# Cross-attention with a routed FFN: a reordered end of the attention, own buffers for copied weights, routed sums on GpSimd, 37 unread transposes

## What was changed

- Attention's end: the normalised values of the last batch are computed, and projected, ahead of the places of batch 1; the last batch's maxima and the differences for the exponentials come ahead of its indices, in a tile of their own (`less`).
- 37 transposes of the identity into a bank that nobody reads stand between the last attention work on TensorE.
- All five copied weight sets have buffers of their own (one of them over `x_sb` and `xn`), and are fetched without a wait.
- `take_y` of a step comes one step later, and ahead of `split_x`.
- The weighted sums of the routed rows move from VectorE to GpSimd, over whole tiles, and are stored in two halves.
- The splitting of weights goes in two column ranges; the input plus output bias is formed after the first split; small constants are formed earlier.

```diff
+        x_mem = sb("x_mem", [P, 2, T, D])
+        x_sb, xn = x_mem[:, 0, :, :], x_mem[:, 1, :, :]
+        w_last = nc.alloc_sbuf_tensor_at("w_last", [P, 2, HID + HID // P * D], F32R, offset=x_at)
-        w_dyn = sb("w_dyn", [P, 2, 2, HID + CW], F32R)
+        w_dyn = sb("w_dyn", [P, DYN - 3, 2, HID + CW], F32R)
...
-            sp.wait_ge(out_ready, RT)
-            sp.dma_start(out_t[:, 0:RT, :], y_out[:, 0:RT, :]).then_inc(stored, 16)
+            for h in range(2):
+                sp.wait_ge(out_ready, h + 1)
+                sp.dma_start(out_t[:, RT // 2 * h:RT // 2 * (h + 1), :], y_out[:, RT // 2 * h:RT // 2 * (h + 1), :]).then_inc(stored, 16)
...
-                pool.tensor_scalar(w_hl[:, e, 0, :], w_raw[:, e, 1, :], 1.0, 1.0, ALU.mult, ALU.mult).then_inc(whi_ready[e], 1)
-                pool.wait_ge(whi_ready[e], 1)
-                pool.tensor_tensor(w_hl[:, e, 1, :], w_raw[:, e, 1, :], w_hl[:, e, 0, :].bitcast(F32),
-                                   ALU.subtract).then_inc(wlo_ready[e], 1)
+                for c in (slice(0, HID), slice(HID, HID + CW)):
+                    pool.tensor_scalar(w_hl[:, e, 0, c], w_raw[:, e, 1, c], 1.0, 1.0, ALU.mult, ALU.mult).then_inc(whi_ready[e], 1)
+                for k, c in enumerate((slice(0, HID), slice(HID, HID + CW))):
+                    pool.wait_ge(whi_ready[e], k + 1)
+                    pool.tensor_tensor(w_hl[:, e, 1, c], w_raw[:, e, 1, c], w_hl[:, e, 0, c].bitcast(F32),
+                                       ALU.subtract).then_inc(wlo_ready[e], 1)
...
-                if i >= 4:
-                    pool.wait_ge(down_done, 2 * first_step(E + i - 4) + 2)
...
-            for i in range(min(4, DYN)):
+            for i in range(DYN):
                 dynamic_weights(i)
...
-                if n >= E and n + 4 - E < DYN:
-                    dynamic_weights(n + 4 - E)
+            pool.wait_ge(share_ready, 1)
+            pool.wait_ge(ld_first, 16)
+            def weighted(rows, k):
+                link(pool.tensor_tensor(rows, rows, share[:, 0:RT, k:k + 1].to_broadcast([P, RT, D]), ALU.mult))
+            weighted(y_first, 0)
+            link(pool.tensor_tensor(x1[:, 0:RT, :], x1[:, 0:RT, :], y_first, ALU.add))
+            pool.wait_ge(ld_second, 16)
+            weighted(y_second, 1)
+            for h in range(2):
+                t = slice(RT // 2 * h, RT // 2 * (h + 1))
+                pool.tensor_tensor(y_out[:, t, :], x1[:, t, :], y_second[:, t, :], ALU.add).then_inc(out_ready, 1)
...
-            act.activation(gate[:], cand[:], ACT.Exp).then_inc(gate_exp_done, 1)
+            act.activation(gate[:, :, 0, :], less[:, :, 0, :], ACT.Exp).then_inc(gate_exp_done, 1)
+            act.activation(gate[:, :, 1, 0:TOP], less[:, :, 1, 0:TOP], ACT.Exp).then_inc(gate_exp_done, 1)
...
             choose(1)
+            normed_values(3)
             places(1)
             second_norm(2)
-            normed_values(3)
             residual(3)
...
-            choose(3)
-            link(dve.tensor_tensor(cand[:, :, 1, 1:2], cand[:, :, 1, 1:2], cand[:, :, 1, 0:1], ALU.subtract))
-            link(dve.tensor_tensor(cand[:, :, 0, :], cand[:, :, 0, :], cand[:, :, 1, 0:1].to_broadcast([P, T, E]), ALU.subtract))
-            dve.tensor_tensor(cand[:, :, 1, 0:1], cand[:, :, 1, 0:1], cand[:, :, 1, 0:1], ALU.subtract).then_inc(cand_less, 1)
+            largest(3)
+            link(dve.tensor_tensor(less[:, :, 0, :], cand[:, :, 0, :], cand[:, :, 1, 0:1].to_broadcast([P, T, E]), ALU.subtract))
+            dve.tensor_tensor(less[:, :, 1, 0:TOP], cand[:, :, 1, 0:TOP], cand[:, :, 1, 0:1].to_broadcast([P, T, TOP]), ALU.subtract).then_inc(cand_less, 1)
+            indices(3)
...
+                    if j % 2 == 1 and st >= 2:
+                        take_y(st - 2)
                     if j % 2 == 1 and 0 <= st + 3 - LEAD < NB:
                         split_x(st + 3 - LEAD)
-                    if j % 2 == 1 and st >= 1:
-                        take_y(st - 1)
-            combine()
-            bias_y(len(STEPS) - 1)
-            take_y(len(STEPS) - 1)
+            bias_y(last)
+            take_y(last - 1)
+            take_y(last)
...
+            def idle_turns(n):
+                for _ in range(n):
+                    pe.transpose(bank[3][:, 0:P], ident[:], ident[:])
+            idle_turns(16)
             ranks(1)
+            project(3)
             turn_x2(2)
+            idle_turns(8)
             gates(2)
-            project(3)
             ranks(2)
+            idle_turns(10)
             turn_x2(3)
+            idle_turns(3)
             gates(3)
```

More of the change, by code:

```diff
@@ L81, in build @@
         bank = [stack.enter_context(nc.psum_tensor(f"bank{i}", [P, 512], F32)) for i in range(8)]
-        x_sb = sb("x_sb", [P, T, D])
+        x_at = (nc.sbuf_base + 31) // 32 * 32
+        x_mem = sb("x_mem", [P, 2, T, D])
+        x_sb, xn = x_mem[:, 0, :, :], x_mem[:, 1, :, :]
+        w_last = nc.alloc_sbuf_tensor_at("w_last", [P, 2, HID + HID // P * D], F32R, offset=x_at)
         ctx_sb = sb("ctx_sb", [P, KEYS // P, D])
@@ L131, in build @@
         rstd1 = sb("rstd1", [P, T])
-        xn = sb("xn", [P, T, D])
         xnT = sb("xnT", [P, NH, HT])
@@ L160, in build @@
         place = sb("place", [P, RT, TOP], U32)
+        less = sb("less", [P, T, 2, E])
         gate = sb("gate", [P, T, 2, E])
@@ L257, in build @@
         ld_first, ld_second = sem("ld_first"), sem("ld_second")
-        out_step, out_ready = sem("out_step"), sem("out_ready")
+        out_ready = sem("out_ready")
         x_t = x.rearrange("b (t p) d -> p (b t) d", p=P)
@@ L275, in w_of @@
         def w_of(n, which):
-            return w_hl[:, n, which, :] if n < E else (w_dyn, w_dyn2)[(n - E) % 4 // 2][:, (n - E) % 2, which, :]
+            if n < E:
+                return w_hl[:, n, which, :]
+            if n == NB - 1:
+                return w_last[:, which, :]
+            return w_dyn2[:, n - E, which, :] if n - E < 2 else w_dyn[:, n - E - 2, which, :]
         def weights_of(st, which):
@@ L363, in _ @@
             sp.dma_start(y_second, y_slots[CAP:2 * CAP].rearrange("(t p) d -> p t d", p=P)).then_inc(ld_second, 16)
-            sp.wait_ge(out_ready, RT)
-            sp.dma_start(out_t[:, 0:RT, :], y_out[:, 0:RT, :]).then_inc(stored, 16)
+            for h in range(2):
+                sp.wait_ge(out_ready, h + 1)
+                sp.dma_start(out_t[:, RT // 2 * h:RT // 2 * (h + 1), :], y_out[:, RT // 2 * h:RT // 2 * (h + 1), :]).then_inc(stored, 16)
             sp.wait_ge(y_summed, TB * E)
             sp.dma_start(out_t[:, RT:T, :], x1[:, RT:T, :]).then_inc(stored_last, 16)
-            sp.wait_ge(stored, 16)
+            sp.wait_ge(stored, 32)
             sp.wait_ge(stored_last, 16)
@@ L409, in _ @@
             link(own_ones(1))
+            link(own_ones(1 + GH))
             pool.wait_ge(var1, 1)
@@ L412, in _ @@
             pool.wait_ge(rstd1_ready, 1)
-            link(own_ones(1 + GH))
             pool.wait_ge(ld_mask, 16)
@@ L446, in _ @@
             pool.wait_ge(v_filled, fills)
[L447 to L452, removed]
             pool.memset(blank[:], 0.0).then_inc(blank_ready, 1)
@@ L462, in _, with residual_input @@
             pool.memset(ones[:], 1.0).then_inc(tri_ready, 1)
+            def residual_input(h):
+                pool.wait_ge(ld_bo, 16)
+                pool.wait_ge(ld_x[h], 16)
+                t = slice(h * TH, (h + 1) * TH)
+                pool.tensor_tensor(xb[:, t, :], x_sb[:, t, :],
+                                   bo_bc[:].unsqueeze(1).to_broadcast([P, TH, D]), ALU.add).then_inc(xb_ready, 1)
             def split_weights(e):
                 pool.wait_ge(ld_w[e], 32)
-                pool.tensor_scalar(w_hl[:, e, 0, :], w_raw[:, e, 1, :], 1.0, 1.0, ALU.mult, ALU.mult).then_inc(whi_ready[e], 1)
-                pool.wait_ge(whi_ready[e], 1)
-                pool.tensor_tensor(w_hl[:, e, 1, :], w_raw[:, e, 1, :], w_hl[:, e, 0, :].bitcast(F32),
-                                   ALU.subtract).then_inc(wlo_ready[e], 1)
+                for c in (slice(0, HID), slice(HID, HID + CW)):
[4 more added lines that the diff above has]
+                                       ALU.subtract).then_inc(wlo_ready[e], 1)
             def second_rstd(b):
@@ L483, in send @@
                                                 x2n[:, t, k, :], None).then_inc(sent, 16)
-            for e in range(4):
+            split_weights(0)
+            residual_input(0)
+            residual_input(1)
+            for e in range(1, 4):
                 split_weights(e)
@@ L508, in _ @@
             for e in range(E):
-                pool.wait_ge(wlo_ready[e], 1)
-            for i in range(min(4, DYN)):
+                pool.wait_ge(wlo_ready[e], 2)
+            for i in range(DYN):
                 dynamic_weights(i)
@@ L681, in first_norm @@
                     normalise(xn, x_sb, mv1, rstd1, t).then_inc(xn_ready, 1)
+            dve.wait_ge(index_ready, 6)
```

(21 more changed lines are left out.)

## What the kernel has to compute

```python
x = x + attention(layernorm(x), ctx, key_mask)     # 16 heads of 8, 4 batches: 256 queries, 64 keys each
n = layernorm(x)                                   # 1024 tokens of 128 features
p = softmax(n @ Wg + bg)                           # 8 experts
_, top = top_k(p, 2)
mask = one_hot(top, 8).sum(-2)
sel = p * mask
sel = sel / (sel.sum(-1, keepdims=True) + 1e-8)
h = gelu(einsum('bsf,efh->bseh', n, W1) + b1)      # hidden 512
y = einsum('bseh,ehf->bsef', h, W2) + b2
x = x + einsum('bsef,bse->bsf', y, sel)
```

## Baseline

| what | value |
|---|---|
| time, median of 3 (lowest, highest) | 186.71 us (185.74, 186.94) |
| profiled execution: its own time, its span | 184.96 us, 183.1 us |
| busy TensorE, VectorE, ScalarE, GpSimd | 137.3, 124.7, 91.2, 92.5 us |
| mean granted TensorE clock | 0.902 |
| granted clock at 64 to 73, 73 to 84, 84 to 139.1 us | 0.77, 0.57, 1.00 |
| granted clock at 139.1 to 146, 146 to 152, 152 to 175 us | 0.85, 0.60, 1.00 |
| a routed step, from one down matmul group to the next (127.13, 131.14, 135.14 us in the chain of waits) | 4.0 us |
| six matmuls of 128x128 by 128x256 in the chain, behind others | 0.68 to 0.71 us |
| `combine` on VectorE, in the chain | 175.91 to 179.05 us |
| store of the routed rows, issue to landing | 2.8 us |

### Its profile

How to read it: one execution, slowest core, us unless ns; L and a number is a source line. 1 busy time by engine, 2 the same in 40 slices (tenths; PEclk the granted TensorE clock), 3 DMA queues, 4 the chain that set the end, 5 groups by cost and what they waited for, 6 DMA issues and landing times.

```text
span 183.1 us, 2683 instructions
## 1 busy us (share of the span) xinstructions
PE 137.3 (75%) x835; PEld 115.9 (63%) x835; DVE 124.7 (68%) x315; ACT 91.2 (50%) x203; POOL 92.5 (51%) x110
## 2 busy tenths in 40 slices
PE   4889269989798943898948788888884198887621
PEld 3554147567577632797848688788884198886520
DVE  4789868698899876426977967777665044456773
ACT  3269145665545230169636656676564047676300
POOL 7689999960532866489831044455555014640000
PEclk9999855999999995559999999999999759999995
DMA  4306999990000101018389800000010500006003
GB/s 136 100 0 110 281 341 338 342 309 27 2 0 0 48 30 44 15 44 204 77 268 402 347 21 29 22 23 23 30 33 8 229 0 4 0 0 170 2 4 115
DMA packets 19255, 19.13 MB, mean 104 GB/s; under 512 B 1937, under 2 KB 17084, under 8 KB 18602
## 3 DMA queue, kind: packets, MB, share of 16 engines
q1 hardware_dynamic: 16818, 11.57, 22.2%
q0 software_dynamic: 2048, 7.24, 11.4%
q10 hardware_dynamic: 376, 0.16, 0.3%
HBM read 7.82 MB, written 6.42 MB: 78 GB/s over the span
## 4 chain that ended last, share of the span: by engine, by line
PE 44%; DVE 34%; issue 12%; ACT 5%; DMA 2%; POOL 1%; DVEq 1%; POOLq 0%
PE bank L1232 18%; DVE k_blk L941 8%; PE bank L1218 8%; PE bank L1005 4%; DVE sumT L743 4%; DVE nmax L727 3%; PE bank L1199 3%; DMA x_sb<-in_x 2%; DVE x L923 2%; ACT q_st L559 2%; PE bank L1016 1%; PE bank L1066 1%; PE bank L1056 1%; PE bank L1187 1%; DVE stats L661 1%
## 5 line engine op out<-in xcount | busy, mean ns | idle before, releaser
L515 POOL DMA_INDIRECT y_slots<-y_rows,probs_mem x26 | 25.6, 984 | 40.3 <-DVE y_rows L917 36.3
L1232 PE MATMUL bank<-k_blk,w_hl 128*128 128x256 f32 x192 | 29.9, 292 | 12.3 <-DVE k_blk L941 12.3
L630 ACT ACTIVATE bank<-bank,bias_cols 128x256 f32<-128x256 f32 x64 | 26.0, 448 | 20.1 <-PE bank L1218 20.1
L1232 PEld LDWEIGHTS bank<-k_blk,w_hl 128*128 128x128 f32 x192 | 24.6, 188 | 15.7 <-issue 13.4
L941 DVE TENSOR_TENSOR k_blk<-bank,k_blk 128x512 fp32r<-128x512 f32 x42 | 28.6, 680 | 4.2 <-ACT k_blk L635 4.2
L635 ACT CAST k_blk<-bank 128x512 fp32r<-128x512 f32 x42 | 25.2, 602 | 0.0
L469 POOL TENSOR_TENSOR w_hl<-w_raw,w_hl 128x1024 fp32r<-128x1024 f32 x8 | 19.0, 2379 | 0.7
L1218 PE MATMUL bank<-x_hi,w_hl 128*128 128x256 f32 x64 | 16.6, 326 | 0.0
L917 DVE COPY y_rows<-bank 128x256 f32<-128x256 f32 x13 | 5.5, 425 | 15.6 <-PE bank L1199 15.2
L1056 PE MATMUL bank<-probs_mem,v_blk 128*128 128x256 f32 x64 | 15.5, 383 | 0.1
L482 POOL DMA_INDIRECT x_slots<-x2n,place x12 | 12.0, 996 | 6.9 <-DVE place L791 3.9
(11 more groups left out here) (167 smaller groups left out, 313.8 us busy)
## 6 DMA issues: line engine op xcount, KB each, us to landing
w_raw<-in_L_ffn_W SPq DMA_DIRECT2D x16, 256.0 KB, 5.6
x_slots<-blank SPq DMA_DIRECT2D x1, 3300.0 KB, 16.6
w_dyn<-w_hl POOLq DMA_DIRECT2D x3, 1024.0 KB, 4.9
q_st<-w_hl POOLq DMA_DIRECT2D x2, 1024.0 KB, 9.7
probs_mem<-x_slots SPq DMA_DIRECT2D x13, 132.0 KB, 2.4
x_sb<-in_x SPq DMA_DIRECT2D x2, 256.0 KB, 4.2
y_slots<-y_rows,probs_mem POOLq DMA_INDIRECT x26, 2.2
k_blk<-k_blk POOLq DMA_DIRECT2D x1, 384.0 KB, 4.1
```

Of the source, the lines that this page charges most:

```text
L515: pool.indirect_dma_start(y_slots[:], bass.IndirectOffsetOnAxis(ap=x_in[:, n, s, P:P + 1].bitcast(U32), axis=0), y_rows[:, n % 4, s, :], N ...
L630: act.activation(bank[j % RING][:, cols], bank[j % RING][:, cols], ACT.Gelu_apprx_tanh, bias=b1_of(st, c0 + k)).then_inc(gelu_done, 1)
L1232: ins = pe.matmul(bank[5 - st % 2][:, 0:BS], weights_of(st, a)[:, w], h[:, j % RING, k * BS:(k + 1) * BS], start=(c0 + k == 0 and m == 0), ...
```

## Forecast, written ahead of the run

The prediction saw three engines passing work around in 21 expert-block steps of about 4.0 us, with TensorE and VectorE waiting on each other. Gains of 8 + 10 + 1.5 less about 1 took 186.7 to 168 us, range 163.5 to 174.5.

## On the chip

New time over old: 0.907, so faster.

| | before | after |
|---|---|---|
| time, median (lowest, highest), 4 runs each | 186.23 us (185.07, 186.94) | 169.28 us (167.72, 170.36) |
| span of the profiled execution | 183.1 us | 165.9 us |
| first down matmul group starts | 83.67 us | 83.51 us |
| last down matmul group ends | 175.04 us | 155.42 us |
| from there to the end | 8.1 us | 10.5 us |

The ratio of times is 0.907, 95% interval 0.897 to 0.917. By the three stretches of the table, 0.2 us came from what precedes the expert blocks and 19.5 us from the blocks (91.4 us before, 71.9 us after); the end gave 2.4 us back.

The account below looks back on a forecast made before the run.

Parts of the forecast that it names:

- The fifth weight set: Expert blocks: its own buffer removes a 5.68 us wait and about 2 us of half-speed matmuls, 8 us gained.
- The copy a step later: Expert blocks: VectorE reaches the subtraction sooner, so steps take 3.5 us instead of 4.0, about 10 us over 21 steps.
- The sum of 18 us: Expert blocks: 8 us from the fifth weight set plus 10 us from the later copy of results.
- The end: After the blocks: routed sums move from VectorE to GpSimd, with about 1 us lost in the sum.
- The chain: At the end: last copy, load, GpSimd's sums (7.2 us) and store end last, about 4 us behind the dense rows.
- most of the 3.1 us gained on VectorE is given back: At the end: the routed chain ending last returns most of the 3.1 us of sums that leave VectorE.
- Ahead of the blocks: Before the expert blocks: the exponential waiting for the last choice starts perhaps 1 to 2 us earlier, 1.5 in the sum.
- transposes that mostly fill idle time and keep the clock up: Ahead of the blocks: the 37 transposes mostly fill TensorE's idle time and keep its clock up; no separate size given.

## Review

### Why the prediction was right in the total and off in two of its terms

The forecast was 168 us, with a range of 163.5 to 174.5; 169.28 us was measured. The main cause of the 17 us is that two waits of the expert blocks are gone together: TensorE's stop for the fifth copied weight set, and VectorE's stand before the transposes of each result, which delayed the next subtraction and so the next matmuls. From the first to the last down matmul group the blocks took 91.4 us before and 71.9 us after, 74.2 us in a second trace of the changed kernel; with these two parts alone in the old kernel they took 73.3 us, and that kernel took 166.92 us in the median, no longer than the whole change.

1. **The fifth weight set, forecast at 8 us (5.68 us of waiting and about 2 us of matmuls at half clock): right in kind, but its size depends on the other part.** With the fetch made late again in the changed kernel, TensorE waited 7.63 us and the time was 179.67 us, 10 us above the changed kernel. With the copy put back into its step, so that the weight set was freed without the later copy, the blocks took 85.8 us, 5.6 us less than before.

2. **The copy a step later, forecast at 4.0 to 3.5 us per step and 10 us in all: right.** Routed steps became 3.53 us, TensorE was busy 28.69 of 29 us, and VectorE's copy, which had idled 15.6 us, idled 0.0. With the copy alone put back, TensorE's 12.3 us of waiting returned and the time was 175.49 us. The dense steps gained more than forecast, 3.8 to 3.0 us: they have no slots to transpose, and from 139 to 152 us TensorE was busy throughout.

   With only one of the two parts, and the rest of the change in place, the blocks were shorter than before by 5.6 us (the weight set) and 6.5 us (the copy); with both by 17 to 19 us, more than these two make together. For one thing, time saved at one wait can turn into waiting at the other: with the fetch late, the stop grew from 5.68 to 7.63 us. For another, with either part put back TensorE's granted clock was 0.50 to 0.70 from 94 to 98 us, behind a wait of 2.9 us; in the kernel before it was 1.00 there. The second trace of the changed kernel has that stretch too, at 0.77 and 0.50; beside its 74.2 us, putting the copy back cost 11.6 us and the late fetch 10.7 us. How the gap divides between these is not shown. The sum of 18 us was right; its division holds only for the two together.

3. **The end, forecast at about 1 us lost: the mis-sized term, 2.4 us.** The chain was the forecast one: the last copy at 145.74 us, scatter, load, four passes on GpSimd to 162 us, 4.3 us behind the dense rows (forecast: about 4). From the end of the last down group to the issue of the last store took 7.0 us instead of 5.8, a loss of the forecast size. The other half lies behind that issue: 3.5 us to the end of the execution, 2.2 us in the kernel before. The forecast had no term for it, and its words, that most of the 3.1 us gained on VectorE is given back, do not agree with its sum, which takes about 1 us off. The stretch was 3.5 us in all four traces in which GpSimd's sums came after the dense rows, and 2.2 to 2.5 us in the four in which the dense rows came last; why is not shown.

   With the sums back on VectorE the time was 165.81 us and the span 3.0 us shorter, with the last down group ending at the same 155.4 us. The passes took GpSimd 6.7 us (forecast 7.2), the same sums VectorE 3.2 us. The Trainium skill, GPSIMD Engine Reference, section Engine selection, advises VectorE for elementwise work because two-input operations on GpSimd are about twice as slow. These sums agree with the advice but not by that factor per pass: 768 columns took 1.5 to 1.9 us on GpSimd and 1.65 us on VectorE, whose operation multiplies and adds at once and so needed two passes for GpSimd's four.

4. **Ahead of the blocks, forecast at 1 to 2 us gained, with transposes that mostly fill idle time and keep the clock up: this step failed.** The exponential that waits for the last choice started at 78.93 instead of 79.22 us, and the first down group at 83.51 instead of 83.67 us. The ten transposes ahead of the last turn of x ran until 75.53 us while its rows were ready at 74.2 us. Without the transposes the exponential started at 77.33 us and the first down group at 81.93 us, 1.7 us ahead of the kernel before; in five traces of kernels that have them it started at 82.4 to 83.5 us. So, by the one trace without them, the rest of the change gave what was forecast here, and the transposes took back 0.5 to 1.6 us of it. The granted clock over 64 to 73 and 73 to 84 us was 0.77 and 0.57, as before; in the second trace of the changed kernel it was 1.00 and 0.69, without the transposes 0.56 and 0.58. That may be their doing in some executions; since the kernel before, which has none, had 0.77 and 0.57, it is not shown.

   Inside the blocks the executions part again. In the first trace of the changed kernel TensorE waited 1.31 us at 93 us. Without the transposes it waited 2.93 us there, since two 128x8 operations of VectorE met GpSimd's weight subtractions and took 1.20 and 1.19 us, and the blocks ended 0.8 us later than in that trace. But the second trace of the changed kernel waited 2.94 us for the same reason, and the kernel before 2.87 us, so the meeting goes with the execution, not with the transposes. The times, 168.60 us without them and 169.28 and 168.44 us with them, do not separate the kernels.

That the total came out within 1.3 us of the forecast is in part luck. In the first trace the terms fell short by 1.3 us ahead of the blocks and 1.4 us at the end, and the blocks gave 1.5 us more than the 18 forecast, helped by the short wait at 93 us. In the second trace, of an execution of 169.90 us, ahead of the blocks 0.9 us were missing, at the end 1.7, and the blocks gave 0.8 us less: all three fell short.

### What to carry to other kernels

When an engine waits in its queue for a result that another engine has not yet produced, and has other work that others need, let it take the result one step later: the copy here cost no less work, but its wait fell from 15.6 to 0 us. Remove waits on the same path together before judging either: alone they shortened the blocks by 5.6 and 6.5 us here, together by 17 or more. Before moving work off a busy engine at the end, compare it with what that engine has left to do by then: VectorE was nearly done, and the same sums took it 3.2 us instead of 6.7.

### What the runs showed of the hardware

- Small VectorE operations with both inputs in SBUF stretched to the end of the GpSimd operation beside them: 128x8 took 1.20 us beside a GpSimd subtraction of 1.27 us, 1.63 us beside one of 2.39 us in the kernel before, and 0.17 us without one. The Trainium skill, SBUF — State Buffer, section Who interferes with whom, says that a VectorE instruction with two SBUF inputs contends with a GpSimd instruction that reads SBUF, and that this contention is an exclusive lock. The traces agree: each stretched operation ends within 0.1 us of the GpSimd piece that began before it.
- GpSimd's multiplication of 128x768 by a broadcast share took 1.47 us, its addition of two full tiles of that size 1.80 us.
- The last scatter of routed rows took 3.14 us to land, against a median of 2.2 us for the 26 of them.
